# Mixture-of-experts routing in a two-layer kernel: inverting the slot list on chip and gathering rows instead of scattering them

**Trace summary.** How to read it: one execution, slowest core, us unless ns; L and a number is a source line. 1 busy time by engine, 2 the same in 40 slices (tenths; PEclk the granted TensorE clock), 3 DMA queues, 4 the chain that set the end, 5 groups by cost and what they waited for, 6 DMA issues and landing times.

```text
span 1063.6 us, 17046 instructions
## 1 busy us (share of the span) xinstructions
PE 692.2 (65%) x4452; PEld 431.1 (41%) x4452; DVE 841.6 (79%) x1702; ACT 528.1 (50%) x1217; POOL 385.1 (36%) x358
## 2 busy tenths in 40 slices
PE   1874366379898989898930452432696877869670
PEld 0332122136454646454510351221475665647450
DVE  4899998499999999999967666623867769495968
ACT  2557433146857676868602721001665656565630
POOL 1565377603121312131210556774232332333320
PEclk9655598599998989899975555665796978889785
DMA  7259911101010101010141001111011111111108
GB/s 243 84 133 179 144 45 50 55 3 40 21 42 20 41 19 39 21 40 22 34 121 50 1 0 36 45 50 45 24 32 31 35 33 31 33 32 37 32 18 237
DMA packets 80124, 58.47 MB, mean 55 GB/s; under 512 B 9922, under 2 KB 71816, under 8 KB 80036
## 3 DMA queue, kind: packets, MB, share of 16 engines
q1 hardware_dynamic: 67108, 38.42, 16.0%
q0 software_dynamic: 8704, 16.87, 5.0%
q10 hardware_dynamic: 4224, 2.10, 0.7%
HBM read 28.89 MB, written 29.50 MB: 55 GB/s over the span
## 4 chain that ended last, share of the span: by engine, by line
DVE 40%; PE 20%; issue 12%; ACT 11%; DMA 7%; POOL 6%; another core or an unknown queue 2%; SPq 1%; ACTq 0%; DVEq 0%; POOLq 0%
DVE work L1082 8%; POOL slots L425 6%; DVE decay L1231 4%; DVE hid_l L1045 4%; PE pb L827 4%; ACT decay L521 4%; DMA results<-res,xrow 3%; DVE x L970 3%; DVE work L1091 3%; DVE work L1224 3%; PE py L709 3%; DMA xrow<-slots 2%; DVE res L1050 2%; PE po L749 1%
## 5 line engine op out<-in xcount | busy, mean ns | idle before, releaser
L431 POOL DMA_INDIRECT results<-res,xrow x144 | 163.6, 1136 | 474.0 <-DVE res L1050 460.3
L1082 DVE TENSOR_TENSOR_SCAN work<-decay,work 128x256 f32<-128x256 f32 x256 | 162.3, 675 | 1.1
L425 POOL DMA_INDIRECT slots<-rows,slot x128 | 136.0, 1062 | 72.4 <-issue 37.1
L533 ACT ACTIVATE hid<-ph,b 128x128 f32<-128x128 f32 x432 | 123.2, 368 | 70.4 <-PE ph L734 53.6
L709 PE MATMUL py<-work,idf 128*128 128x512 f32 x256 | 144.4, 653 | 1.1 <-DVE work L1091 0.5
L749 PE MATMUL po<-w,hid_h 128*128 x576 | 122.4, 292 | 0.0
L690 PE MATMUL pb<-parts,pick 96*128 96x512 bf16 x256 | 87.2, 422 | 51.3 <-DVE work L1091 27.6
L525 ACT COPY xrT<-px 128x256 f16<-128x256 f16 x144 | 53.3, 370 | 132.4 <-PE px L717 132.1
L521 ACT ACTIVATE decay<-big,avec 128x512 f32<-128x512 f32 x128 | 82.5, 711 | 71.8 <-DVE work L1082 43.1
L748 PE MATMUL po<-w,hid_l 128*128 x576 | 113.9, 233 | 0.0
L1045 DVE TENSOR_TENSOR hid_l<-hid,hid_h 128x512 f16<-128x512 f32 x144 | 98.4, 683 | 16.3 <-ACT hid_h L539 16.0
(11 more groups left out here) (189 smaller groups left out, 1427.4 us busy)
## 6 DMA issues: line engine op xcount, KB each, us to landing
slots<-xrow SPq DMA_DIRECT2D x2, 4644.0 KB, 30.0
xrow<-slots SPq DMA_DIRECT2D x144, 64.5 KB
decay<-in_w SPq DMA_DIRECT2D x32, 256.0 KB, 3.9
decay<-results SPq DMA_DIRECT2D x16, 256.0 KB, 3.5
big<-results SPq DMA_DIRECT2D x16, 256.0 KB, 4.7
results<-res,xrow POOLq DMA_INDIRECT x144, 2.3
x<-in_x SPq DMA_DIRECT2D x4, 512.0 KB, 6.0
slots<-rows,slot POOLq DMA_INDIRECT x128, 2.3
```

What stands on the lines that cost most here:

```text
L425: e.indirect_dma_start(slots_dram[l], bass.IndirectOffsetOnAxis(slot[:, k, t:t + 1], 0), rows[:, t, :], None).then_inc(s_disp[l][i], 16)
L431: e.indirect_dma_start(res_dram[l], bass.IndirectOffsetOnAxis(ids_of(j % XR), 0), res[:, j % XR, :], None, bounds_check=NRES - 1, oob_is_e ...
L533: ins = e.activation(hid[:, j % 2, c * P:(c + 1) * P], hidden(l, j)[:, c * P:(c + 1) * P], ACT.Gelu, bias=b1[:, col(en * HC + (l * NE * HC ...
L1082: ins = e.tensor_tensor_scan(work[:, 2 + n % 2, sl], decay[:, n, sl], work[:, n % 2, sl], 0.0, ALU.mult, ALU.add)
```

**Timings so far.**

| | before |
|---|---|
| device time, median of 3 runs (lowest to highest) | 1061.29 us (1056.98 to 1066.93) |
| profiled execution: time / span | 1065.33 us / 1063.6 us |
| busy: TensorE / VectorE / ScalarE / GpSimd | 692.2 / 841.6 / 528.1 / 385.1 us |
| mean granted TensorE clock, share of full speed | 0.785 |
| VectorE split L1045, mean (x144) | 683 ns |
| VectorE result sum L1050, mean (x144) | 409 ns |
| GpSimd scatter of rows L425, mean (x128) | 1062 ns |
| GpSimd sending of results L431, mean (x144) | 1136 ns |
| VectorE busy, 200 to 300 / 300 to 400 / 400 to 500 us | 91.08 / 96.20 / 97.13 us |
| DMA: moved / mean rate | 58.47 MB / 55 GB/s |

**Task.**

```python
# 4096 tokens of 128 channels, f32
xn = layernorm(x)
x = x + scan_block(xn) + experts(xn, ...)      # layer 0: selective scan, 16 states
xn = layernorm(x)
x = x + head_attention(xn) + experts(layernorm_affine(x), ...)   # layer 1: 16 heads of 8

# experts: 8 of them, each 128 -> 512 -> 128, two per token
probs = softmax(xf @ Wg.T + bg)
tp, ti = top_k(probs, 2);  tp = tp / (tp.sum() + eps)
y = sum over k of  tp[k] * (gelu(xf @ W1[ti[k]].T + b1[ti[k]]) @ W2[ti[k]].T + b2[ti[k]])
```

**Patch.** The slot list is turned round on chip. For each of 64 columns of 128 pairs, one matrix marks the row within a block (`low_one`, 128 x 128) and another the block (`high_one`, 128 x 72, with the pair's number as value); 128 small matmuls in each layer sum their products in PSUM, which gives for each slot the pair that sits in it (`pair_of`), and its token (`row_of`). The list in DRAM with its filling, and the scatter, are gone: the rows are written to DRAM in token order by SyncE, and GpSimd gathers each block's rows by an indirect DMA, six blocks ahead, into a ring of eight; results have a ring of four of their own. In layer 0 the matrices are built during groups 0 and 1 of the scan (`low_one` and `high_row` on VectorE, `high_one` on GpSimd), the blocks begin in the middle of group 1, with 9 to 11 in a group, and the last five ticks stand behind the scan. In layer 1 the matrices are built inside `route`, with five of eight `high_one` chunks on VectorE, and every group carries nine blocks. Each engine loads a block's expert number once. In the attention the sum matrix `t_` is stored transposed, so that the product of L1231 reads it along its innermost axis with stride one, and the four products of L1208 stand in two ticks instead of three.

```diff
-FIRST = 2
-BPG = BLOCKS // (GROUPS - FIRST)
-ROWF = 2 * D + 2
+TICKS = ((0, 9, 10, 10, 10, 11, 11, 11), (9,) * GROUPS)
+LATE = 6
+BPG = 9
+ROWF = 2 * D
 DRAIN = 5
 BACK = 4
 HR = 3
-DISP = 4
 XIN = 4
-XR = 6
-assert BLOCKS >= 2 * TILES + NE - 1 and BPG % XR == 0 and BPG + DRAIN - 1 <= NS
+XR = 8
+RR = 4
+AHEAD = 6
+PAIRS = 2 * TILES
+CHUNK = 8
+CHUNKS = PAIRS // CHUNK
...
-        slots_dram = [dram(f"slots{l}", [BLOCKS * P, ROWF], F16) for l in range(2)]
+        rows_dram = [dram(f"rows{l}", [NTOK, ROWF], F16) for l in range(2)]
...
+        low_one = arena[:, 0:CHUNK * P].bitcast(BF16).rearrange("p (r i c) -> p r i c", r=2, c=P)
+        high_one, high_row = (arena[:, 2 * HID + k * CHUNK * BLOCKS:2 * HID + (k + 1) * CHUNK * BLOCKS].bitcast(BF16)
+                              .rearrange("p (r i c) -> p r i c", r=2, c=BLOCKS) for k in range(2))
...
+        def highs(e, c):
+
+            for i in range(CHUNK):
+                q = c * CHUNK + i
+                ins = e.tensor_scalar(high_one[:, c % 2, i, :], count_h[:, 0:BLOCKS], at_f[:, 1, q:q + 1],
+                                      float(P * (q + 1)), ALU.is_equal, ALU.mult)
+            return ins
...
+                for g in range(GROUPS):
+                    e.wait_ge(s_rlo, l * GROUPS + g + 1)
+                    e.dma_start(rows_dram[l][g * GC:(g + 1) * GC, :].rearrange("(t p) c -> p t c", p=P),
+                                rows[:, g * TG:(g + 1) * TG, :]).then_inc(s_rout, 16)
+                e.wait_ge(s_rout, 16 * GROUPS * (l + 1))
                 e.dma_start(b2, a[f"b2_{l}"]).then_inc(s_b2, 16)
...
-                def block_rows(g, j, used):
-                    if used:
-                        e.wait_ge(s_sent[j % XR], turn(l, g, j) * 16)
-                    e.dma_start(xrow[:, j % XR, :], slots_dram[l][bass.ds(blockno(0, g, j) * P, P), :])\
-                        .then_inc(s_row[j % XR], 16)
-
-                for j in range(BPG):
-                    block_rows(FIRST, j, l * BPG + j >= XR)
-                for g in range(FIRST + 1, GROUPS):
-                    for j in range(BPG):
-                        block_rows(g, j, True)
-                for r in range(XR):
-                    e.wait_ge(s_sent[r], 16 * (l + 1) * (BLOCKS // XR))
...
-                st.seq(e.iota(rows_id, pattern=[[P, TILES]], base=0, channel_multiplier=1))
-                e.wait_ge(s_rlo, (l + 1) * GROUPS)
-                e.wait_ge(s_zeroed[l], 16)
                 e.wait_ge(s_slot, l + 1)
-                part = TILES // DISP
-                for k in range(2):
-                    for i in range(DISP):
-                        if k == 1:
-                            e.wait_ge(s_disp[l][i], 16 * part)
-                            st.seq(e.iota(rows_id[:, i * part:(i + 1) * part], pattern=[[P, part]],
-                                          base=NTOK + i * part * P, channel_multiplier=1))
-                        for t in range(i * part, (i + 1) * part):
-                            e.indirect_dma_start(slots_dram[l], bass.IndirectOffsetOnAxis(slot[:, k, t:t + 1], 0),
-                                                 rows[:, t, :], None).then_inc(s_disp[l][i], 16)
-                for g in range(FIRST, GROUPS):
-                    for j in range(BPG):
-                        e.wait_ge(s_res, blockno(l, g, j) + 2)
-                        hold()
-                        e.indirect_dma_start(res_dram[l], bass.IndirectOffsetOnAxis(ids_of(j % XR), 0),
-                                             res[:, j % XR, :], None, bounds_check=NRES - 1,
-                                             oob_is_err=False).then_inc(s_sent[j % XR], 16)
+                for c in POOL_HIGH if l else range(CHUNKS):
+                    if l or c >= 2:
+                        e.wait_ge(s_inv, l * CHUNKS + c - 1)
+                    highs(e, c).then_inc(s_high1, 1)
+
+                e.wait_ge(s_rout, 16 * GROUPS * (l + 1))
+                e.wait_ge(s_idx, l + 1)
+
+                def fetch(b):
+
+                    at = l * BLOCKS + b
+                    if at >= XR:
+                        e.wait_ge(s_xr, at - XR + 1)
+                    e.indirect_dma_start(xrow[:, b % XR, :], None, rows_dram[l],
+                                         bass.IndirectOffsetOnAxis(row_of[:, b:b + 1], 0)).then_inc(s_row[b % XR], 16)
+
+                def send(b):
+
+                    e.wait_ge(s_res, l * BLOCKS + b + 2)
+                    e.indirect_dma_start(res_dram[l], bass.IndirectOffsetOnAxis(pair_of[:, b:b + 1], 0),
+                                         res[:, b % RR, :], None, bounds_check=NRES - 1,
+                                         oob_is_err=False).then_inc(s_sent[b % RR], 16)
+
+                for b in range(AHEAD):
+                    fetch(b)
+                for b in range(BLOCKS):
+                    if b + AHEAD < BLOCKS:
+                        fetch(b + AHEAD)
+                    send(b)
...
+            def invert(l, c):
+
+                e.wait_ge(s_low1, l * CHUNKS + c + 1)
+                for i in range(CHUNK):
+                    e.matmul(po[:, 0:BLOCKS], low_one[:, c % 2, i, :], high_one[:, c % 2, i, :],
+                             start=(c == 0 and i == 0), stop=False)
+                    ins = e.matmul(po[:, 0:BLOCKS], low_one[:, c % 2, i, :], high_row[:, c % 2, i, :],
+                                   start=False, stop=(c == CHUNKS - 1 and i == CHUNK - 1))
+                ins.then_inc(s_inv, 1)
 
...
-            def head_group(g, with_blocks=True, wrap=True):
-                for i in range(BPG):
-                    if with_blocks:
-                        blocks_at(1, g, i, wrap)
+            def head_group(g, expert):
+                for i, tick in enumerate(ticks_of(1, g)):
+                    blocks_tick(1, tick, expert)
                     if i == 1:
                         head_products(g)
-                    if i >= BPG - 4:
-                        head_sum(g, i - (BPG - 4))
-
-            for g in range(0, FIRST):
-                head_group(g, with_blocks=False)
+                    for quarter in {7: (0, 1), 8: (2, 3)}.get(i, ()):
+                        head_sum(g, quarter)
+
+            for c in range(CHUNKS):
+                invert(1, c)
             e.wait_ge(s_b2p, 2)
-            head_group(FIRST, wrap=False)
-            for g in range(FIRST + 1, GROUPS):
-                head_group(g)
-            for i in range(BPG, BPG + DRAIN):
-                blocks_at(1, GROUPS - 1, i)
+            expert = experts_of(e)
+            for g in range(GROUPS):
+                head_group(g, expert)
+            for tick in range(BLOCKS, BLOCKS + DRAIN):
+                blocks_tick(1, tick, expert)
...
+            def lows(l, c):
+
+                if c >= 2:
+                    e.wait_ge(s_inv, l * CHUNKS + c - 1)
+                for i in range(CHUNK):
+                    q = c * CHUNK + i
+                    e.tensor_scalar(low_one[:, c % 2, i, :], count_h[:, :], at_f[:, 0, q:q + 1], None,
+                                    ALU.is_equal)
+                if l == 0 or c in POOL_HIGH:
+                    e.wait_ge(s_high1, POOL_HIGH.index(c) + CHUNKS + 1 if l else c + 1)
+                else:
+                    st.seq(highs(e, c))
+                e.tensor_scalar(high_row[:, c % 2, :, :].rearrange("p i c -> p (i c)"),
+                                high_one[:, c % 2, :, :].rearrange("p i c -> p (i c)"), 0.0, row_f[:, 0:1],
+                                ALU.is_gt, ALU.mult).then_inc(s_low1, 1)
+
+            def rows_at(l):
+
+                e.wait_ge(s_inv, (l + 1) * CHUNKS)
+                v = po[:, 0:BLOCKS]
+                st.seq(e.tensor_scalar(empty, v, 0.0, float(NRES + P), ALU.is_equal, ALU.mult))
+                st.seq(e.scalar_tensor_tensor(out=pair_of[:, :], in0=v, scalar=float(-P), in1=empty,
+                                              op0=ALU.add, op1=ALU.add))
+                e.tensor_scalar(row_of[:, :], pair_of[:, :], NTOK - 1, None, ALU.bitwise_and).then_inc(s_idx, 1)
...
-                st.seq(e.tensor_copy(slot[:, :, :], slotf))
+                st.seq(e.tensor_copy(slot, slotf.rearrange("p k t -> p (k t)")))
+                e.tensor_scalar(at_i[:, 0, :], slot, P - 1, None, ALU.bitwise_and)
+                st.seq(e.tensor_scalar(at_i[:, 1, :], slot, 7, None, ALU.logical_shift_right))
+                st.seq(e.tensor_copy(at_f, at_i))
...
+                for c in range(CHUNKS if l else 0):
+                    lows(l, c)
...
+            def block_out(l, b):
+                at = l * BLOCKS + b
+                e.wait_ge(s_l2, at + (HR + 1))
+                if at >= RR:
+                    e.wait_ge(s_sent[b % RR], 16 * (at // RR))
+                e.tensor_reduce(res[:, b % RR, :], po[:, 0:2 * D].rearrange("p (k d) -> p d k", k=2), AX_X, ALU.add)\
                     .then_inc(s_res, 1)
...
+            def scan_group(g):
+                ticks = ticks_of(0, g)
```

(138 more changed lines are left out.)

208 lines of the change are left out of this document (87 added, 121 removed).

**Estimate beforehand.** Layer 0 was taken as bound by VectorE, layer 1 by the chain through one tick; 684 + 8 x 36 + 12 = 984 instead of 1036, 52 us less, with layer 0 about +1, gave 1011 us, range 985 to 1034.

**Outcome.** New time over old: 0.9616, so faster.

The kernel after takes 1022.67 us (median of 10 runs, 1015.95 to 1033.81), the kernel before 1062.04 us in the runs beside it; the ratio is 0.9616, 95% interval 0.9577 to 0.9655, so 3.8% less. Ratios are taken over executions in the faster of two states alone, so they can differ a little from the quotient of two medians. The profiled execution took 1019.32 us with a span of 1017.6 us, where before it was 1065.33 and 1063.6.

A forecast was written before the change was run, and what follows sets the result against it.

The forecast's parts named there:

- The start of the blocks: Layer 1: blocks start after the one-hot work, at about 684 us, instead of at 737 behind the 64 scatters.
- the end of routing: Layer 1: routing was taken to end at 658 us, the point from which the start of the blocks was counted.
- one-hot work: Layer 1, before the first block: short and longer VectorE instructions, index arithmetic and bias split, about 25 us in all.
- The group: Layer 1: eight groups of nine blocks replace six of twelve, at 36 us each, with VectorE at about 31 us.
- 12 of drain: End of layer 1: 12 us of drain added after the eight groups.
- The stall behind the ring: Layer 1: a row buffer's wait for results to leave, 3.75 us and the load after it, goes.
- Layer 0: Layer 0 comes out about even: idle time saved against one-hot work and a drain, sum about +1 us.
- the idle time of 19 us between 180 and 220 us: Layer 0: VectorE idles 11 us, then 8 us, while the scatter runs; that should go.
- the drain behind the scan: Layer 0: a drain behind the scan costs about 8 us.
- The slower side: Short instructions cost 0.3 us, layer 0's idle stretch stays, groups take 45 us: about 1140 us; slower had chance 0.02.

**Why the prediction was right.**

The forecast was 1011 us (985 to 1034), and the time was 1022.67 us; the forecast gain of 50 us was measured as 39.

*The main cause.* Layer 1's blocks no longer wait behind 64 scatters, so the first one starts at 679 us and not at 737, and they run beside the attention of all eight groups instead of six. The two go together, since the blocks of the first group cannot run before the first gather. With the blocks put back into six groups of twelve, the new kernel took 1067.03 us, ratio 0.9988 to the old one: nothing was left, though the inversion and all else stayed. With all eight groups loaded and the first block and the first group's attention delayed by 35 us, the ratio was 0.9912, so 0.9 of the 3.8% were left. An early start without the even spread (groups 0 to 5 with twelve blocks each) was not tried. The reason lies in the price of a group: 31.4 us without a block, 37.8 us with nine, 48.5 us with twelve. Attention alone leaves VectorE idle for over 9 us in each group while TensorE does 32 sum matmuls in one go (9.21 us), and TensorE idle for 18.6 us before them; blocks fill such holes. The first nine cost 6 us in all, a further one 3.6 us. The on-chip inversion by itself buys nothing: it keeps VectorE from the attention for 25 us, where the scatter ran on GpSimd beside it, and with the blocks in six groups the new kernel was 0.9% slower than the old one with the same layout of t_ (0.9988 against 0.9900).

*The second cause*, which the name of the change does not tell: the sum matrix of the attention is stored transposed, so that a product of 128 x 1024 elements reads with stride one. It fell from 2.0 to 1.22 us, 32 times. With the old layout put back, the new kernel took 1045.92 us (ratio 0.9831 instead of 0.9616), so the layout carries 23 of the 39 us in the new schedule; alone in the old kernel it gave 10.6 us (ratio 0.9900), of which the trace shows 6.3 us behind the first block of layer 1. Seen from either side, the layout is worth 1.0% alone and 2.2% on top of the rest, and the rest 1.7% alone and 2.9% on top of the layout. The parts do not add up, since each is worth what the other lets through: VectorE's work in a group fell by 2.8 us in the old schedule and by 2.9 in the new one, the group itself by 0.8 us in the old and by 3.3 in the new. "The rest" also holds smaller edits that no run takes apart, such as the products and sums of the attention in fewer ticks and one load of an expert's number for each block.

*The start of the blocks, forecast at 684 us, measured at 679.* Right by luck, as errors cancelled. I took 658 us for the end of routing. That row of the chain was the 12th of the 64 scatters; the view showed the longest pieces alone. Routing ended at 643.5 us, 14.5 us earlier, and the scatter took 88 us, not 73. Against that stood what the forecast left out: beside the 24.8 us of one-hot work (647.0 to 671.8 us; I had put 25 for it with all index arithmetic), 3 us for the weights of the choices and the indices, 4 us from there to the first transposes, in which the first gather is issued and lands, and 3 us by which layer 1 began later.

*The group, forecast at 36 us.* The eight groups took 301 us, 37.6 each. This is the term that was too small: 13 us in all. The direction of both parts was right (fewer blocks, a cheaper product), and VectorE's work fell to 29.5 us where I had said 31; the 37.4 us that I started from held a product too many, a group had 35.3. VectorE's idle time in a group shrank from 12.6 to 8.4 us, and not to the 5 us of the forecast. In the group of 790 to 828 us, 4.9 us of it is one wait for a down projection, in the tick in which TensorE does 16 sum matmuls between two blocks:

```profile
819.30 3.62 PE L833 MATMUL pb<-decay,idf 128*128 128x256 f32 x16
```

```profile
826.03 0.42 DVE L1081 TENSOR_REDUCE res<-po 128x128 f32<-128x256 f32 x1 [4.86 <-PE po L739]
```

The sums now stand in two ticks and not four; whether four would shorten the group was not tried. Behind the last t_ product it was 37.4 us to the end, where the forecast has 12 of drain and the 27.6 us that followed before. So on the span, the start was 5 us early, the groups 13 us long and the end 2 us short.

*The stall behind the ring (a buffer that waits for results to leave, 3.75 us, and the load after it, 1.9 us), forecast to go.* It went, but no run shows a gain from it. With twelve blocks in a group, the new kernel with its ring of eight needs 48.5 us, and the old one with the same layout of t_ 47.2 (283.2 / 6). That speaks for slack that the next ticks take up, but the two also spread the attention over nine and over twelve ticks. Gathering five ahead instead of six made no difference (0.9589 against 0.9616). I tried no kernel that changes the ring of before alone, so its worth stays open. What must not come in is a wait of GpSimd for results to land: with one in front of every gather, behind the send, the kernel took 1077.59 us.

*Layer 0, forecast at +1 us.* 2.8 us later at the point where its results are added. Its parts held roughly: the idle time of 19 us between 180 and 220 us went (it was only 9.7 us in another execution of the old schedule, so it is a varying quantity), 12.7 us of VectorE work came in between 120 and 540 us (391.0 to 403.7 busy; forecast 15), and the drain behind the scan made the way from the last scan to the results 7.5 us longer (12.8 to 20.3; forecast 8). What the forecast did not have is a hole of 7 us at 232 us, where a split waits for ScalarE, which first does 16 exponentials of the next group. Layer 0 is bound by VectorE, and work was added to it: there is no gain there.

*The slower side* (0.3 us for each short instruction, 45 us for a group) did not come true: short one-hot instructions cost 0.17 us (eight in 1.39 us), near the 0.13 us of the estimate, and a group 37.6 us.

On the stride, the page "SBUF — State Buffer" of the Trainium skill (Door 1: The DMA port swizzle) says that reads which share a 16-byte line of the memory go at full rate and that each access crossing to a new line pays, so that four fp32 values are the reach of a free stride. The trace agrees as far as it goes: a stride of eight fp32 values made the product 1.6 times as long (2.0 against 1.22 us). No run here tried a stride within four.

**What to carry to other kernels.**

Where a preparatory step holds back a pipeline, look at what runs beside it and what a unit of that costs with and without the pipeline's work: removing the wait pays only if the pipeline may start in the units that stood empty. Before pricing a wait from the chain, read the timeline for the first and last instruction of the group, since the chain lists its longest pieces. A stall that stands in the chain once per round can be slack, and only a run that takes out the stall alone can tell; there was none here. And a cheaper instruction is worth its full time only in the schedule in which its engine is the one waited for: the same layout gave 23 us after the change and 10.6 us before it, 6.3 of them in layer 1's trace.

**What the runs showed of the hardware.**

- The same one-hot instruction (128 x 72, bf16, one scalar compared and multiplied) took 0.17 us on VectorE (1.36 us for eight) and 0.62 to 0.65 us on GpSimd (4.97 to 5.17 us for eight), 3.7 times as long, and VectorE waited twice for 1.99 us and once for 0.95 us for the three chunks left to GpSimd.
- Before the first gather of layer 1, GpSimd stood for 7.01 us and the first one then took 2.02 us, against 0.94 us for those behind it. Only the last 0.8 us of that wait lie behind the ready indices (674.8 to 675.6 us).
- An indirect gather of one block, waited for each time, took 2.75 us: 0.94 us of GpSimd and 1.8 us to land.
- Beside the scatter of layer 0, between 180 and 220 us, VectorE waited for 19.0 us in one execution, up to 3.4 us at a time, and for 9.7 us in another of the same schedule, most of it in one wait of 7.4 us for the bias rows. With the scatter gone, VectorE was idle there for 0.2 us. The granted clock of TensorE in the two halves of that stretch was 0.59 and 0.55 in the first execution, 0.83 and 0.74 in the second, and 0.66 and 1.00 in the kernel after. What came first, the waits or the low clock, no run shows.
- Writing a 128 x 256 fp32 product with a stride of eight values took VectorE 0.62 us, against 0.42 us with stride one (eight of each).
- The same sum matmul (128 x 256, fp32) took 0.29 us in an attention group without blocks, at a mean granted clock of 0.67 (32 in 9.21 us), and 0.23 us in a group with nine blocks, at a mean of 0.86 (16 in 3.62 us).
